# A stack of four graph layers on one core: layer 1's left scores sent through DRAM, and step 2's loop reordered with layer-3 rows on ScalarE and GpSimd

**Profile.** One profiled execution on the slowest core, in us unless ns is written; L12 is line 12 of the kernel. 1 busy time (PEld: TensorE's weight loads), 2 busy tenths in 40 slices (PEclk: granted clock), 3 DMA queues, 4 the chain that ended last, 5 costly groups with the idle time before them and its releaser, 6 DMA issues.

```text
span 756.0 us, 8546 instructions
## 1 busy us (share of the span) xinstructions
PE 675.2 (89%) x2865; PEld 451.5 (60%) x2865; DVE 548.3 (73%) x1328; ACT 362.8 (48%) x608; POOL 61.6 (8%) x73
## 2 busy tenths in 40 slices
PE   2999999999997688999889999999998069898897
PEld 2755764478883445997554444444443058687797
DVE  6423436944455789762789999999999879988862
ACT  4382137911333653452687988883000825456200
POOL 1300000003117000000000000000000044220000
PEclk9999999999998999999999999999999569899999
DMA  8510010001000000000000010000000020000001
GB/s 321 199 20 0 1 28 1 0 0 36 22 29 18 0 1 1 2 1 1 0 1 0 0 43 0 1 0 0 2 0 14 0 75 1 0 1 0 1 29 47
DMA packets 13981, 16.98 MB, mean 22 GB/s; under 512 B 3963, under 2 KB 12579, under 8 KB 13933
## 3 DMA queue, kind: packets, MB, share of 16 engines
q1 hardware_dynamic: 13244, 16.00, 6.3%
q10 hardware_dynamic: 688, 0.39, 0.2%
HBM read 13.62 MB, written 2.77 MB: 22 GB/s over the span
## 4 chain that ended last, share of the span: by engine, by line
PE 47%; DVE 41%; ACT 6%; issue 4%; POOL 2%; DMA 1%; DVEq 0%; ACTq 0%; POOLq 0%
PE ps L502 35%; DVE xres L1429 13%; PE ps L871 4%; DVE cand L1599 3%; PE ps L716 2%; DVE probs L1400 2%; PE ps L878 2%; PE ps L540 2%; DVE cand L1390 2%; DVE gT L1610 2%; DVE xres L1724 2%; DVE xres L1594 1%; PE ps L628 1%; DVE xres L1717 1%; POOL probs L491 1%
## 5 line engine op out<-in xcount | busy, mean ns | idle before, releaser
L502 PE MATMUL ps<-wide,adjT 128*128 128x512 f32 (+3 forms) x242 | 105.7, 592 | 0.0
L502 PE MATMUL ps<-adjT,h 128*128 128x512 f32 (+3 forms) x264 | 101.4, 542 | 1.8 <-DVE probs L1400 1.8
L1429 DVE SCALAR_TENSOR_TENSOR xres<-probs,stat 128x1354 f32<-128x1354 f32 x65 | 101.4, 1626 | 0.0
L502 PEld LDWEIGHTS ps<-wide,adjT 128*128 128x128 f32 (+3 forms) x242 | 45.0, 186 | 58.9 <-issue 58.9
L502 PEld LDWEIGHTS ps<-adjT,h 128*128 128x128 f32 (+1 forms) x264 | 49.4, 189 | 49.8 <-issue 40.4
L502 PE MATMUL ps<-h,gT 128*128 128x257 f32 (+3 forms) x242 | 57.4, 394 | 0.0
L502 PE MATMUL ps<-wide,probs 128*128 128x257 f32 (+3 forms) x242 | 53.4, 380 | 0.0
L1057 ACT ACTIVATE waste<-probs,stat 128x1354 bf16<-128x1354 f32 (+2 forms) x34 | 45.1, 1326 | 15.4 <-DVE stat L1425 14.5
L502 PEld LDWEIGHTS ps<-h,gT 128*128 128x128 f32 (+3 forms) x242 | 46.3, 195 | 8.0
L502 PEld LDWEIGHTS ps<-wide,probs 128*128 128x128 f32 (+3 forms) x242 | 44.6, 185 | 7.8
L502 PE MATMUL ps<-wb,hT 128*128 128x256 f32 (+5 forms) x176 | 42.0, 394 | 3.6 <-ACT hT L948 2.8
(11 more groups left out here) (293 smaller groups left out, 1222.4 us busy)
## 6 DMA issues: line engine op xcount, KB each, us to landing
probs<-in_adj SPq DMA_DIRECT2D x10, 677.0 KB, 14.6
wb<-in_L_gnn_U SPq DMA_DIRECT2D x6, 256.0 KB, 3.1
x_rows<-y SPq DMA_DIRECT2D x10, 128.0 KB
wide<-x_rows SPq DMA_DIRECT2D x1, 1280.0 KB
out_rows<-xres SPq DMA_DIRECT2D x10, 128.0 KB
xres<-in_x SPq DMA_DIRECT2D x2, 512.0 KB, 5.3
probs<-in_adj SPq DMA_DIRECT2D x1, 391.4 KB
wb<-in_L_gnn_weight ACTq DMA_DIRECT2D x1, 256.0 KB, 4.1
```

What stands on the lines that cost most here:

```text
L502: last = pe.matmul(dst, lhsT, rhs, start=(k == 0), stop=(k == len(pairs) - 1))
L1429: c.lag(V.scalar_tensor_tensor(dumps[t % 2], probs[:, t, :], limit[:, t:t + 1], probs[:, t, :], ALU.is_ge, ALU.mult, accum_out=S["mass"][: ...
```

**Timings so far.**

| what | value |
|---|---|
| time, median of 3 runs (range) | 759.91 us (757.66 to 760.05) |
| the profiled execution: its own time, its span | 757.83 us, 756.0 us |
| mean granted TensorE clock | 0.966 of full speed |
| busy share of the span: PE, DVE, ACT, POOL | 89%, 73%, 48%, 8% |
| chain that ended last: PE, DVE, ACT, issue | 47%, 41%, 6%, 4% |
| 101 to 162 us (layer 1): PE busy, DVE, ACT | 60.19, 39.78, 41.67 us |
| 605 to 691 us (loop of step 2): PE, DVE, ACT, POOL busy | 74.41, 76.34, 38.81, 28.15 us |
| 691 to 708 us (up to layer 3's big product): PE, DVE, ACT busy | 12.98, 11.85, 12.02 us |
| granted clock in 605-623, 623-657, 657-691, 691-708 us | 0.61, 0.99, 0.91, 0.90 |
| GpSimd tensor_tensor of 128 x 256 (L477) | 724 ns |

**Computes.**

```python
# layer 1: attention over the graph, and two gates
h = x @ W_sa
s_left = h @ a_sa[0, :Hd]
s_right = h @ a_sa[0, Hd:]
scores = s_left[:, None] + s_right[None, :]
e = jnp.where(adj_a != 0, jnp.exp(-jax.nn.leaky_relu(scores, 0.01)), 0.0)
attn = e / (jnp.sum(e, axis=1, keepdims=True) + 1e-05)
x_a = attn @ h
x_b = adj_b @ (x @ W_gcnb) + b_gcnb
return jax.nn.sigmoid(attn_a * x_a + attn_b * x_b)
...
# layer 2: two steps, each keeps the largest logits of a row up to 0.9 of the softmax mass
A = _adj_from_feats(Xa, W1, W2, W3)
Xf = Rf @ Xf
Xb = Rb @ Xb
Xa = A @ Xa
Z = Z + (Xf @ U1[s] + Xb @ U2[s] + Xa @ U3[s])
...
Y = X + Z
return (Y - mu) / jnp.sqrt(var + LN_EPS) * gamma + beta     # x3 = x2 + this
...
# layer 3
support = a_norm @ x
out = jax.nn.relu(support @ W.T + b)
```

**Patch.** In layer 1 the product of a tile's rows has one column more, so that it gives the left score too, as a column. The synchronising engine stores these columns to a DRAM buffer, group by group, and then loads that buffer back as a row on all partitions; TensorE's `left_scores` and ScalarE's `take_left` are gone, and ScalarE's score rows wait for the load.

In the loop of step 2 the compare of tile k stands ahead of an addition, and it is the addition of tile k - 4 and not k - 3. TensorE's products use three PSUM banks in turn for the first tiles, and product 0 stands ahead of the turning of tile 1. For tiles 0 to 7 the two operations that make `x3` are on ScalarE (`centre`) and GpSimd (a multiplication by gamma and an addition), and VectorE takes only the statistics; tiles 8 to 10 keep VectorE's own. The roots and norms of ScalarE have a new order.

```diff
@@ -95,7 +95,7 @@
         gT, gT_parts = shared("gT", [P, 2 * NT * P], "gT_parts")
         wb1 = sb("wb1", [P, C, 2 * D])
-        wb2 = sb("wb2", [P, C, 2 * D + 5])
+        wb2 = sb("wb2", [P, C, 2 * D + 6])
         rowv = sb("rowv", [P, 3, D])
         part = sb("part", [P, 2, D])
@@ -114,16 +114,17 @@
         flag_i = sb("flag_i", [1, 2], I32)
         gates = sb("gates", [P, NT, 2])
-        gpre = sb("gpre", [P, NT, 3])
+        gpre = sb("gpre", [P, NT, 4])
         ps = ctx.enter_context(nc.psum_tensor("ps", [P, 8, BANK], F32))
         psf = ps[:].rearrange("p b n -> p (b n)")
         x2_dram = nc.dram_tensor("x2_rows", (N, D), F32).ap()
+        left_dram = nc.dram_tensor("left_scores", (N,), F32).ap()
...
         h1 = wide[:, 0:NT * D].rearrange("p (t n) -> p t n", n=D)
         hh1 = wide[:, NT * (D + 2):NT * (2 * D + 3)].rearrange("p (t n) -> p t n", n=D + 1)
-        w_hh, w_xb = wb2[:, :, 0:D + 3], wb2[:, :, D + 3:2 * D + 5]
+        w_hh, w_xb = wb2[:, :, 0:D + 4], wb2[:, :, D + 4:2 * D + 6]
         fb = wide[:, 0:NT * 2 * D].rearrange("p (t n) -> p t n", n=2 * D)
         x3 = wide[:, 0:NT * D].rearrange("p (t n) -> p t n", n=D)
@@ -167,7 +168,6 @@
         h_low = wide_parts[:, NT * D:2 * NT * D].rearrange("p (t n) -> p t n", t=NT)
         wsaT = yflat[:, 0:C * D].rearrange("p (c n) -> p c n", c=C)
-        w_left = yflat[:, C * D:C * D + C * P].rearrange("p (c n) -> p c n", c=C)
         xa_row = part
         wl3 = wb2[:, 1, 0:2 * D].rearrange("p (s n) -> p s n", s=2)
@@ -222,8 +222,8 @@
         wlr_made = sem("wlr_made")
         wlr_ready = sem("wlr_ready")
-        left_made = sem("left_made")
-        left_ready = sem("left_ready")
+        left_out = sem("left_out")
+        left_in = sem("left_in")
         hh_made = sem("hh_made")
         hh_taken = sem("hh_taken")
@@ -282,7 +282,8 @@
         w3T_ready = sem("w3T_ready")
         x2_biased = sem("x2_biased")
-        x3_ready = sem("x3_ready")
+        x3_made = sem("x3_made")
+        centred = sem("centred")
         adj_high_ready = sem("adj_high_ready")
         adj_low_ready = sem("adj_low_ready")
@@ -335,8 +336,8 @@
         V3_BANKS = (0, 1, 2, 3, 5, 6, 0, 1, 2, 3, 5)
         PARTS = (range(0, 4), range(4, 8), range(8, NT - 1), range(NT - 1, NT))
-        ROOTS = [(1, PARTS[0]), (2, PARTS[0]), (1, PARTS[1]), (1, PARTS[2]), (2, PARTS[1]), (1, PARTS[3]), (2, PARTS[2]),
-                 (2, PARTS[3])]
+        ROOTS = [(kind, part) for part in PARTS for kind in (1, 2)]
+        LAST_BANKS = (6, 5, 4, 6, 5, 4, 6, 5, 6, 5, 6)
         L3_BANKS = (2, 3, 6, 7, 0, 1, 4, 5)
@@ -367,7 +368,12 @@
         def out_bank(m):
-            return 5 + m % 2
+            return 5 + m % 2 if m < NT else LAST_BANKS[m - NT]
+
+        def adds_until(t):
+
+            before = [k for k in range(t) if LAST_BANKS[k] == LAST_BANKS[t]]
+            return before[-1] + 1 if before else 0
         def row_tiles(dram):
@@ -413,6 +419,19 @@
                 sp.dma_start(w13[:, :, (1 + s) * A:(2 + s) * A], chunks(w3)).then_inc(l2_in, 16)
                 sp.dma_start(w2s[:, s * A:(s + 1) * A], w2).then_inc(l2_in, 16)
+
+            full = (NT - 1) * P
+            left_full = left_dram[0:full].rearrange("(t p) -> p t", p=P)
+            for g, group in enumerate(GROUPS):
+                sp.wait_ge(hh_taken, group[-1] + 1)
+                some = [t for t in group if rows(t) == P]
+                span = slice(some[0], some[-1] + 1)
+                sp.dma_start(left_full[:, span], gpre[:, span, 2]).then_inc(left_out, 16)
+                if len(some) < len(group):
+                    sp.dma_start(left_dram[full:N].rearrange("(p o) -> p o", o=1), gpre[0:TAIL, NT - 1, 2:3]).then_inc(
+                        left_out, 16)
+            sp.wait_ge(left_out, 16 * (len(GROUPS) + 1))
+            sp.dma_start(left, bcast(left_dram)).then_inc(left_in, 16)
             sp.wait_ge(l0_made, NT)
@@ -490,6 +509,13 @@
                 ch.tell(nc.gpsimd.tensor_tensor(kept, masked[0:r, :], probs[0:r, t, :], ALU.mult), product_ready)
+            pool.wait_ge(vec_in, 32)
+            pool.wait_ge(x2_in, 32)
+            for t in (*PARTS[0], *PARTS[1]):
+                pool.wait_ge(centred, t + 1)
+                ch.link(nc.gpsimd.tensor_tensor(y[:, t, :], y[:, t, :], rowv[:, 0, :], ALU.mult))
+                ch.tell(nc.gpsimd.tensor_tensor(x3[:, t, :], y[:, t, :], x3[:, t, :], ALU.add), x3_made)
+
@@ -574,22 +600,17 @@
                             [(hT[:, c, t * P:t * P + r], wb1[:, c, 0:D]) for c in range(C)]).then_inc(l0_made, 1)
-            def left_scores(g):
-
-                pe.wait_ge(hT_ready, 6 + 2 * g + 2)
-                q, w = SLICES[g]
-                product(bank(turn_bank(1, g, 0), P, w), [(w_left[:, c, :], hT[:, c, q:q + w]) for c in range(C)]
-                        ).then_inc(left_made, 1)
-
             def layer1_rows(tiles):
                 for t in tiles:
                     r, b = rows(t), 2 + t % 2
+                    if t == tiles[0]:
+                        pe.wait_ge(hT_ready, 6 + 2 * (t // 4) + 2)
                     if t < 2:
                         pe.wait_ge(l0_taken, 8)
                     else:
                         pe.wait_ge(hh_taken, t - 1)
-                    product(bank(b, r, D + 3), [(hT[:, c, t * P:t * P + r], w_hh[:, c, :]) for c in range(C)]
+                    product(bank(b, r, D + 4), [(hT[:, c, t * P:t * P + r], w_hh[:, c, :]) for c in range(C)]
                             ).then_inc(hh_made, 1)
@@ -616,7 +637,6 @@
             turn_rows(1, 0, h1)
             layer0_sums(2, 1)
-            left_scores(0)
             layer1_rows(GROUPS[0])
             layer0_rows(2)
@@ -631,20 +651,15 @@
             pe.wait_ge(l0_taken, NT)
             first_sums(0)
-            left_scores(1)
             layer1_rows(GROUPS[1])
-            pe.wait_ge(left_ready, 1)
             turn_rows(1, 2, h1)
             first_sums(1)
-            left_scores(2)
             layer1_rows(GROUPS[2])
             first_sums(2).then_inc(sums_made, 1)
             for k in range(len(SLICES)):
-                if k == 1:
-                    pe.wait_ge(left_ready, 2)
-                if k == 2:
-                    pe.wait_ge(left_ready, 3)
+                if k:
+                    pe.wait_ge(hT_ready, 6 + 2 * k + 2)
                 for c in range(0 if k else 1, C):
                     sums_turned((0, 4, 6)[k] + c, h1, c, k).then_inc(sums_made, 1)
@@ -734,13 +749,15 @@
                     r = rows(t)
                     m = step * NT + t
-                    if t < NT - 1:
+                    if step and t == 1:
+                        turn_weights(step, 1)
+                    if t < NT - 1 and (t or step == 0):
                         turn_weights(step, t + 1)
                     pe.wait_ge(pT_ready, 3 * m + 3)
                     if m == 1:
                         pe.wait_ge(sx_taken, SX_EARLY)
-                    if m >= NT + 2:
-                        pe.wait_ge(ax_added, t - 1)
+                    if step and adds_until(t):
+                        pe.wait_ge(ax_added, adds_until(t))
                     elif m >= 2:
                         pe.wait_ge(ax_taken, min(m - 1, NT))
@@ -933,6 +950,13 @@
                         std_ready)
+            def centre(tiles):
+
+                act.wait_ge(rstd_ready, ROOTS.index((1, tiles)) + 1 + 3 * len(GROUPS))
+                for t in tiles:
+                    ch.tell(nc.scalar.activation(y[:, t, :], y[:, t, :], ACT.Identity, bias=S["shift"][:, t:t + 1],
+                                                 scale=S["rstd"][:, t:t + 1]), centred)
+
             def apply_to(tiles):
@@ -975,32 +999,25 @@
                                              accum_out=S["rowsum"][0:r, t:t + 1]), rowsum_ready)
-            def take_left(g):
-                q, w = SLICES[g]
-                act.wait_ge(left_made, g + 1)
-                ch.tell(nc.scalar.copy(left[:, q:q + w], ps[:, turn_bank(1, g, 0), 0:w]), left_ready)
-
             def take_hh(tiles):
                 for t in tiles:
...
                     act.wait_ge(hh_made, t + 1)
                     ch.link(nc.scalar.copy(hh1[0:r, t, 0:D], ps[0:r, 2 + t % 2, 0:D]))
-                    ch.tell(nc.scalar.copy(gpre[0:r, t, :], ps[0:r, 2 + t % 2, D:D + 3]), hh_taken)
+                    ch.tell(nc.scalar.copy(gpre[0:r, t, :], ps[0:r, 2 + t % 2, D:D + 4]), hh_taken)
             norm_rows(0, h1, xres, ACT.Relu, h_ready)
             norm_rows(1, h1, xres, ACT.Relu, h_ready)
-            take_left(0)
             take_hh(GROUPS[0])
             norm_rows(2, h1, xres, ACT.Relu, h_ready)
-            take_left(1)
             take_hh(GROUPS[1])
-            take_left(2)
             take_hh(GROUPS[2])
+            act.wait_ge(left_in, 16)
             for t in range(NT):
                 r = rows(t)
                 ch.tell(nc.scalar.activation(probs[0:r, t, :], left[0:r, :], ACT.Identity,
```

(61 more changed lines are left out.)

**Forecast.** TensorE was taken to bound layer 1, and VectorE with TensorE to pace step 2's loop. From 759.9 us, 2.3 for layer 1 and 3.3 for step 2 were taken off, giving near 754.3 us, range 750 to 758.5.

**Effect.** New time over old: 1.0087, so slower.

| kernel | median us | lowest to highest | ratio to before, 95% interval |
|---|---|---|---|
| before | 758.50 | 757.66 to 760.05 (5 runs) | |
| changed | 765.70 | 763.87 to 766.59 (5 runs) | 1.0087, 1.0066 to 1.0108 |

A forecast was written before the change was run, and what follows sets the result against it.

The forecast's parts named there:

- 2.3 us saved in layer 1: Layer 1: TensorE saves 4.7 us, but later score rows on ScalarE leave about 2.3 us of it.
- 3.3 in step 2: Step 2: the last product ends near 685 and not 690.8; the tail gives half back, leaving 3.3 us.
- TensorE's saving in layer 1: Layer 1: without left-score products and their weight loads, TensorE's sums end about 4.7 us earlier, at 156.8.
- The store's time: Layer 1: storing the left scores to DRAM as single words lands in 3.4 us, like the 1 KB column loads.
- The broadcast: Layer 1: loading 677 KB back from DRAM takes 5.3 to 6 us, like the 512 KB load or a little later.
- The gain inside step 2's loop: Step 2's loop: compares first keep TensorE at about 6.1 us a tile; last product ends near 685, not 690.8.
- The tail: Behind step 2's loop: GpSimd's 5.8 us for tiles 4 to 7, then 2.6 us of statistics, give back half the gain.
- The chain behind the last addition: End of step 2: tiles 8 to 10 keep their old chain of 17 us behind the last addition.
- The other side: In-order waits on GpSimd's rows take the loop's gain, transfers take 15 us: about 763 us; chance of slower 0.08.
- the weight copies of tile 10: Step 2, slower case: ScalarE's and VectorE's waits on GpSimd's rows hold these up and take the whole loop's gain.

**Why the prediction was wrong.**

The kernel was forecast 5.6 us faster, at 754.3 us, in a range of 750 to 758.5, and came out 7.2 us slower by the medians (765.70 beside 758.50). The sum had two terms, 2.3 us saved in layer 1 and 3.3 in step 2; both were mis-sized, and both turned sign.

**The main cause of the measured outcome is that both halves of the change put a hand-off between engines on the path that is longer than the work it takes away.** In layer 1 it is a chain of two transfers, the store of the left scores and the load that brings them back, of 14.1 us, for 0.50%: with layer 1's half alone the kernel took 763.29 us beside 759.61. In step 2 it is that ScalarE and GpSimd make the layer-3 input rows of tiles 4 to 7 in place of VectorE, which idles 10.68 us for them, for 0.37%: step 2's half alone took 761.08 beside 759.61, and with nothing but these four tiles put back on VectorE it took 756.24. With tiles 0 to 3 put back too it took 754.41. So by the medians the rest of step 2's half, the compares ahead of additions above all, gained 5.2 us, and the rows of tiles 0 to 7 on ScalarE and GpSimd cost 6.7, of which tiles 4 to 7 are 4.8.

**TensorE's saving in layer 1 was right.** What TensorE no longer does for the left scores was read from weight loads as 4.7 us. The changed kernel's sums end 3.73 us sooner (157.68 and not 161.41), and it had entered the stage 0.78 us later (its 22 matmuls of the last layer-0 sums start at 86.91 and not 86.13), which makes 4.5 us of saving.

**The store's time was the failed step of layer 1.** The left scores go out to DRAM in single words and come back as a row on all partitions. The store was put at 3.4 us, after a load of 256 single words, and took 8.33 us from the first issue of its last two transfers to the landing. The broadcast was put at 5.3 to 6 us and took 5.68. So the score rows start at 129.3 us and not near 124, and their 32 us of ScalarE work end at 161.6; TensorE is ready 7.41 us too early. Why the store takes so long is shown only in part. With layer 1's half alone and the words laid in another order in DRAM it took 6.09 us and not 8.36, and the score rows started at 126.62 and not 129.55. The number of small packets was the same in both, 348, and the last lay before 116.8 us, 4.5 and 6.8 us ahead of the landing; so neither the count nor the moving of the words makes the difference, and its cause stays open. The Trainium skill says in "DMA: Bandwidth & Descriptors", under "Rules for kernel authors", to coalesce small transfers, since under 64 KB one pays mostly overhead. The measurement agrees: these 1.3 KB took longer to land than the 677 KB behind it.

**A second term of layer 1 was not in the sum: the clock.** TensorE's idle of 7.41 us is followed by 44 matmuls of 12.18 us where they took 9.87, at a granted clock of 0.50 to 0.54 in their first 5 us and not 1.00. So 3.1 us of delay became 5.4 us at the next stage (177.10 and not 171.70). The Trainium skill describes this in "TensorE: Matmul & The Clock Gate", section "HAM oscillation — how this bites in real kernels": a wait between two blocks of matmuls lets the next one start cold. The trace agrees with that. At the entry of step 2's loop the profiled execution is 3.4 us late, but that point moves by up to 4.6 us between executions with the same layer 1; the timed runs put layer 1's loss at 3.7 us.

**The gain inside step 2's loop was right in kind and too large.** In this loop VectorE compares a tile, TensorE makes its product, and VectorE adds it. Compares ahead of additions were said to keep TensorE fed. They do: the wait of 3.50 us ahead of tile 3's compare is gone, and TensorE ran without a gap to 668 us. The last product was forecast 5.8 us sooner and came 3.8 us sooner after the loop's entry, because the product of tile 8 stood 2.29 us for the addition of tile 6, which came behind VectorE's last compare, and then took 6.70 us at the lower clock and not 4.95. With all layer-3 rows kept on VectorE, the compares ahead, the three banks and the earlier first product gave 754.41 us beside 759.61, ratio 0.9933 (0.9912 to 0.9954). So the forecast of 754.3 us fits another kernel, the one that takes these and leaves the rest; by another sum, so it is no credit to this one.

**The tail was the failed step of step 2.** It was said to give back half of the loop's gain, with tiles 8 to 10 keeping their old chain. It gave back twice the gain: from the start of the last product to layer 3's big product it took 30.28 us and not 22.42. The sum had counted GpSimd's operations (8 of 0.72 us) and the statistics, but from the wrong start, and it had left out that VectorE stands still for them. GpSimd's operations for tiles 4 to 7 begin only at 685.17, when ScalarE has done the weights of tile 10, an adjacency copy and the norm of tiles 0 to 3; and these stand behind VectorE's statistics of tiles 0 to 3, which had waited for GpSimd themselves, until 674.58. VectorE works in order and idled 10.68 us, so the additions of tiles 9 and 10 and the rows of tiles 8 to 10 stood behind the wait. The chain behind the last addition did keep its time, 15.6 us where it had 17.1, as forecast with 17; but the last addition itself came 9.7 us behind the end of its product, and before 0.4. With the centring of tiles 4 to 7 moved ahead in ScalarE's list the wait of GpSimd fell from 10.69 to 6.81 us and the part on step 2 came to 759.90 beside 759.19, ratio 1.0002 (0.9977 to 1.0027); from the loop's entry to the big product its trace has 104.69 us and not 107.17, while the times with either order overlap. So by the traces the order of that list makes a part of the loss; how the rest divides between GpSimd's own time and the two hand-offs stays open.

**The other side had been named.** The prediction had, as the strongest way to a slower kernel, waits in order on GpSimd's rows together with two transfers of 15 us, at about 763 us. The transfers took 14.1 us. It had the mechanism nearly whole, and the side it stands on was given a chance of only 0.08. One piece of it was not the price: the weight copies of tile 10 did wait behind a root on ScalarE, but the product that needs them started 4.9 us after they were done.

**What to carry to other kernels.**

In this kernel, moving work from a busy engine to an idle one would have paid only if every engine that reads the result had something else ahead of it in its list. Before moving, write down when the new owner can start (what stands in its list and in its feeder's list), and not only how long its operations take: here some 6 us of GpSimd work cost a wait of 10.68 us, where VectorE itself needed 6.9 us with its statistics. A small vector that goes out to DRAM in single words and must come back as a broadcast row can cost more than a few matmuls that make the row in place: here 14.1 us of waiting against 4.5 us of TensorE. Take such a store's price from a store, and not from a load of the same size: the load of 256 single words landed in 3.4 us, the store in 8.3.

**What the runs showed of the hardware that was not expected.**

- A store of single words to DRAM landed long after its packets had passed. With layer 1's part of the change alone, the 348 small packets of the last two stores all lie before 116.8 us, and the landing is at 123.56, 8.36 us behind the first issue. With the same words in another order in DRAM the packets are as many and lie in the same place, and the landing is at 121.34, 6.09 us behind. This is from one trace of each; what the time goes to is not shown.
- GpSimd and VectorE slowed each other in the changed kernel. A GpSimd operation of 128x256 took 1.94 us while VectorE ran a long operation with two inputs from SBUF, and 0.73 us when it did not; VectorE's own two operations took 1.97 and 1.98 us there, 1.63 and 1.57 before. The timeline, GpSimd and then VectorE:

```profile
666.51 1.94 POOL L517 TENSOR_TENSOR wide<-y,wide 128x256 f32<-128x256 f32 x1
668.52 1.94 POOL L516 TENSOR_TENSOR y<-y,rowv 128x256 f32<-128x256 f32 x1
670.54 0.73 POOL L517 TENSOR_TENSOR wide<-y,wide 128x256 f32<-128x256 f32 x1
...
665.88 1.97 DVE L1744 SCALAR_TENSOR_TENSOR xres<-probs,stat,xres 74x1354 f32<-74x1354 f32 x1
667.89 1.98 DVE L1825 TENSOR_TENSOR probs<-xres,probs 74x1354 f32<-74x1354 f32 x1
```

The Trainium skill names this in "GPSIMD Engine Reference", section "Key points": GpSimd shares its SBUF interfaces with VectorE, with contention where a VectorE instruction has two SBUF inputs. The rows above agree with it: each of the two slowed GpSimd operations ended 0.6 us behind the VectorE operation that it overlapped. GpSimd's eight operations for tiles 0 to 3 follow one another without a gap, so the two ended them 2.4 us later, and VectorE waited 3.43 us for them.
